# Order of the second half's combine and the late row statistics on VectorE in an mLSTM attention and mixture-of-experts kernel

**Trace summary.** How to read it: one execution, slowest core, us unless ns; L and a number is a source line. 1 busy time by engine, 2 the same in 40 slices (tenths; PEclk the granted TensorE clock), 3 DMA queues, 4 the chain that set the end, 5 groups by cost and what they waited for, 6 DMA issues and landing times.

```text
span 643.7 us, 13886 instructions
## 1 busy us (share of the span) xinstructions
PE 566.8 (88%) x3613; PEld 469.2 (73%) x3613; DVE 430.6 (67%) x883; ACT 344.5 (54%) x769; POOL 336.6 (52%) x312
## 2 busy tenths in 40 slices
PE   3778889989999963549999999999999999999993
PEld 1334677878787852438888888888888888888882
DVE  4564476778777777926676666766667666676672
ACT  3446446777777768024555545455455555545541
POOL 5423133554636445033656666666566566566653
PEclk9889887999999985559999999999999999999998
DMA  7875227777777789334667666666666666676662
GB/s 218 265 235 162 58 72 196 188 197 207 219 195 191 209 242 226 52 110 117 164 149 177 168 150 166 173 153 155 174 165 153 173 168 150 165 176 150 155 172 28
DMA packets 75251, 106.99 MB, mean 166 GB/s; under 512 B 13786, under 2 KB 56800, under 8 KB 75200
## 3 DMA queue, kind: packets, MB, share of 16 engines
q1 hardware_dynamic: 47744, 69.47, 39.5%
q0 software_dynamic: 18240, 28.17, 21.1%
q10 hardware_dynamic: 9216, 8.65, 4.0%
HBM read 76.77 MB, written 19.01 MB: 149 GB/s over the span
## 4 chain that ended last, share of the span: by engine, by line
PE 68%; DVE 10%; DMA 7%; issue 5%; ACT 4%; POOL 3%; SPq 2%; ACTq 0%; DVEq 0%; POOLq 0%
PE weighs L1398 5%; PE bank L1430 5%; PE bank L1426 5%; PE weighs L1399 5%; PE bank L1427 5%; PE weighs L1400 5%; PE dots L1398 5%; PE dots L1400 5%; PE dots L1399 5%; PE bank L1413 5%; PE bank L1300 4%; DMA kn<-in_ctx 3%; PE dots L1282 2%; PE bank L1385 2%; DMA out_rows<-x 2%
## 5 line engine op out<-in xcount | busy, mean ns | idle before, releaser
L1190 POOL DMA_INDIRECT out_rows<-ys,index x71 | 150.7, 2123 | 114.1 <-DVE ys L1064 80.9
L1181 POOL DMA_INDIRECT xg<-token_table,index x71 | 71.2, 1003 | 43.2 <-DVE index L1029 18.9
L1047 DVE TENSOR_TENSOR htl<-bank,hth 128x512 fp32r<-128x512 f32 x71 | 49.1, 692 | 60.2 <-ACT hth L699 60.2
L1069 DVE TENSOR_TENSOR w3l<-w,w3h 128x1024 fp32r<-128x1024 f32 x71 | 86.3, 1216 | 0.4 <-ACT w3h L709 0.4
L1426 PE MATMUL bank<-w3l,hth 128*128 128x256 f32 x284 | 76.5, 302 | 1.3 <-DVE w3l L1069 1.3
L709 ACT CAST w3h<-w 128x1024 fp32r<-128x1024 f32 x71 | 74.8, 1053 | 0.0
L1300 PE MATMUL bank<-aug,c 128*128 128x99 f32 (+2 forms) x512 | 65.1, 282 | 6.6 <-DVE c L860 6.5
L1427 PE MATMUL bank<-w3h,hth 128*128 128x256 f32 x284 | 70.9, 283 | 0.0
L1300 PEld LDWEIGHTS bank<-aug,c 128*128 128x128 f32 x512 | 62.1, 198 | 11.7 <-DVE c L860 10.8
L1064 DVE TENSOR_SCALAR ys<-bank,pc 128x256 f32<-128x256 f32 x71 | 34.3, 484 | 46.5 <-ACT pc L718 35.7
L704 ACT CAST xh<-bank 128x256 fp32r<-128x256 f32 x70 | 26.2, 374 | 67.2 <-PE bank L1385 67.2
(11 more groups left out here) (174 smaller groups left out, 1244.2 us busy)
## 6 DMA issues: line engine op xcount, KB each, us to landing
w<-in_w3T SPq DMA_DIRECT2D x71, 512.0 KB, 3.8
w12l<-in_w12T SPq DMA_DIRECT2D x24, 256.0 KB, 3.7
aug<-in_ctxv SPq DMA_DIRECT2D x16, 264.0 KB, 3.8
w12h<-in_x SPq DMA_DIRECT2D x16, 256.0 KB, 3.7
w12l<-in_ctxT SPq DMA_DIRECT2D x16, 256.0 KB, 4.0
qbd<-w12h SPq DMA_DIRECT2D x64, 64.0 KB
x<-in_x SPq DMA_DIRECT2D x16, 256.0 KB, 3.2
out_rows<-x ACTq DMA_DIRECT2D x16, 256.0 KB, 2.9
```

What stands on the lines that cost most here:

```text
L1047: v.tensor_tensor(HTL[o][:].rearrange("p k s -> p (k s)"), bank[5][:], HTH[o][:].bitcast(F32).rearrange("p k s -> p (k s)"), ALU.subtract) ...
L1069: v.tensor_tensor(W3L[i][:], W3[i][:], W3H[i][:].bitcast(F32), ALU.subtract).then_inc(w3l_ready, 1)
L1181: q.indirect_dma_start(out=XG[x][:], out_offset=None, in_=table, in_offset=bass.IndirectOffsetOnAxis(ap=index[:, j:j + 1], axis=0)).then_i ...
L1190: q.indirect_dma_start(out=out, out_offset=bass.IndirectOffsetOnAxis(ap=index[:, j:j + 1], axis=0), in_=YS[o][:], in_offset=None, compute_ ...
```

**Timings so far.**

| what | value |
|---|---|
| median of 3 runs | 644.21 us (639.84 to 645.26) |
| the profiled execution's own time | 645.55 us |
| its span | 643.7 us |
| PE (TensorE matmul) busy | 566.8 us (88%) |
| VectorE (DVE) busy | 430.6 us (67%) |
| ScalarE (ACT) busy | 344.5 us (54%) |
| GpSimd (POOL) busy | 336.6 us (52%) |
| stretch 110 to 125 us: PE, DVE, ACT, POOL busy | 14.96, 10.89, 11.41, 7.17 us |
| stretch 155 to 170 us: PE, DVE, ACT, POOL busy | 13.35, 11.60, 10.78, 8.69 us |
| granted TensorE clock in both stretches | 1.00 |

**Computes.**

```python
# x, ctx: (16, 256, 256); 8 heads of 32; 8 experts of 512, the best two for each token
def mlstm(q, k, v, igate, fgate):                       # per head
    cs = cumsum(log_sigmoid(fgate))
    log_D = where(tril, cs[:, None] - cs[None, :] + igate[None, :], -inf)
    m = max(log_D, -1)
    C = (q @ (k / sqrt(DH)).T) * exp(log_D - m)
    norm = maximum(abs(sum(C, -1)), exp(-m))
    return C / (norm + 1e-6) @ v

q = layernorm(x)
gates = concat([q, ctx, ctx]) @ kernels + biases
x = x + headnorm(mlstm(q, ctx, ctx, *gates)) * weight   # normalised over each head's 32
t = layernorm(x)
top2, probs = softmax over the two best of t @ gate.T
x = x + sum over the two: prob * (silu(t @ w1) * (t @ w2)) @ w3
```

**Patch.** In each step VectorE runs `combine(1)`, the two multiplications of the second half, ahead of the four instructions of `statistics` (and ahead of their wait for `x2_ready`). The instructions and all other orders stay.

```diff
                     st.then(v.scalar_tensor_tensor(least[:], wden[:], HEAD_EPS, wden[:], ALU.mult, ALU.mult))
-                if late:
-
-                    dve.wait_ge(x2_ready, lb + 1)
-                    statistics(late_steps, lb, X[i][:].rearrange("p c h d -> p c (h d)"), st3, mv3)
                 if has(b, 0):
                     combine(1)
                 if isinstance(b, int) and b == 0:
                     preactivation(1)
                     maxima(1)
+                if late:
+
+                    dve.wait_ge(x2_ready, lb + 1)
+                    statistics(late_steps, lb, X[i][:].rearrange("p c h d -> p c (h d)"), st3, mv3)
                 if post:
 
                     dve.wait_ge(sq_ready, b)
```

**Effect.** Change in run time: +1.3%.

| kernel | median | range | runs |
|---|---|---|---|
| before | 642.46 us | 639.84 to 645.26 | 4 |
| after | 651.5 us | 649.43 to 653.12 | 4 |

The ratio is 1.0132, 95% interval 1.0099 to 1.0165: the change costs about 9 us. The median before is that of four executions; the 644.21 us shown ahead of the prediction is that of the first three. The profiled execution of the kernel after took 652.34 us, with a span of 650.5 us.

A forecast was written before the change was run, and what follows sets the result against it. TensorE was taken as nearly full, with an equally long loop through ScalarE and VectorE binding. Some 14 steps x 0.7 us, about 10 us, less 1 us, added 9 to 644.2 us: 653 us, range 643 to 661 us.

The forecast's parts named there:

- The statistics would come later: Attention steps: with the 1.29 us combine ahead of the statistics, lnv starts about 1.3 us later, moving exponentials, lnz, sc and x2n.
- 0.58 us of the delay would be absorbed: ScalarE's exponentials often waited for TensorE's exponents before, 7.0 us in twelve steps; so the loop grows only about 0.7 us a step.
- a second loop: Attention steps: a loop through ScalarE and VectorE, from x2n around to x2n, is as long as a step and binds.
- The link of the loop: From ScalarE's copy of TOT the loop was said to run through VectorE's chain from wabs to least, then the statistics.
- 14 steps of 0.7 us less 1: Some 14 steps growing 0.7 us make about 10 us; 1 us off where the combine fills statistics' waits for GpSimd.
- TensorE's gain from an earlier C: TensorE's wait for C, 0.26 us a step, could be given back; little of it kept, as the next combine comes later.
- The rival: Follow-ups' rival: later x2n store delays SyncE's load of x, then kn, GpSimd's vw and TensorE; no chance given.

**Why the prediction came out right in size, and which step was wrong.**

The forecast was 653 us (643 to 661), slower by over 1% with a chance of 0.60. It added 9 us to a kernel before of 644.2 us. Measured were 651.5 us against 642.5, 9.0 us more, a ratio of 1.0132. That the sum came out so close is partly luck, as its terms show below.

**The main cause.** In most steps TensorE's second scores are ready about 1 us after VectorE's chain for the previous batch ends with `least`. The old order took the late statistics, 1.15 us, right then, early enough for ScalarE. In the new order VectorE waits 1.06 us for the scores, multiplies for 1.29 us, and takes the statistics after that. ScalarE meets its root, which needs them, ahead of the exponentials, `x2n` and the copy of `TOT` in its queue, and TensorE's next values wait for that copy. This closes a loop of 10.39 us, and the step becomes 10.39 us long, against a mean of 9.98 before; over eleven steps of the traces that is 5.0 us, and the last full step, on the same loop, lost 2.3 us more. Two runs show it. With ScalarE's root moved behind the exponentials and VectorE still in the new order, the shortest steps were 9.78 us and the time 646.1 us; the same move in the old order gave steps of 9.75 us at best and 645.6 us, so that the swap cost nothing measurable there.

**The statistics would come later, and ScalarE's queue would carry the delay on: right, but the delay was put too small.** The prediction said that the root would start about 1.3 us later, by the length of the combine, and that the exponentials and `x2n` behind it would move. ScalarE's wait for the statistics rose from 9.3 to 31.9 us in the twelve steps, 1.9 us a step. The root started 3.34 us behind the end of `least` on the mean, against 1.40 before, since VectorE's wait for the scores came on top of the combine. The Trainium skill, "TensorE: Matmul & The Clock Gate", section "Architectural detail: the array is 16× 32×32, not 1× 128×128", calls the queues of ScalarE and VectorE strictly first in, first out. The trace agrees: in one step of the kernel after the exponents were complete at 152.54, the buffer was read by 151.9, and the exponentials ran at 153.45, right behind the root.

**ScalarE's exponentials waited for TensorE anyway, and 0.58 us of the delay would be absorbed: right in kind.** That wait, 7.0 us before, is gone. From the root to `x2n` ScalarE needed 1.76 us in each step after, against 2.37 to 3.05 us before, 0.9 us less on the mean.

**That a second loop, through the copy, `wabs` to `least`, the statistics and the root, is as long as a step and binds before the change: wrong.** The prediction read this from two joints, a 0.15 us wait behind the copy and a wait for the statistics in eleven of twelve steps. Both waits are real, but waits at two joints do not show that the loop around them has no slack. With the loads of `aug` and `kn` put ahead of the load of `x`, the old order ran its steps in 9.36 us and the whole kernel in 636.1 us, with a chain of waits made of TensorE alone from 150 to 165 us; in the step looked at, the statistics were ready 1.0 us before the root read them. What made the step 9.98 us before was TensorE's own work of about 9.36 us and its waits: 3.4 us for GpSimd's `vw`, behind the late load of `kn`, and 3.1 us for C, in twelve steps. With the loads early neither wait is left.

**The link of the loop was wrong too.** The prediction ran it through VectorE's chain from `wabs` to `least`. In the kernel after that chain ends 1.03 us before the scores in most steps; the loop runs from the copy through TensorE's values and scores.

**The sum, 14 steps of 0.7 us less 1: the total right, the terms not.** The regular steps grew by 0.46 us, not 0.7, since the old step already held time lost to the load of `kn`. In the traces eleven of them make 5.0 us. Another 2.3 us came in the last full step, which takes 12.20 and 12.18 us in the two traces of the kernel after and 9.92 us before: a DMA issue of 1.24 us and a granted clock of 0.63 lay on the new loop. Nothing in the prediction had this. With the loads early in both orders the swap costs about 11 us, 1.07 us in each regular step: the full size shows only where the other limit is out of the way.

**TensorE's gain from an earlier C: rightly put at little.** The combine does start sooner, 0.07 us behind its scores instead of 0.7 us on the mean of ten steps, and TensorE's wait for C, 3.1 us in twelve steps, is gone. But its wait for ScalarE's copy, 8.9 us, came in its place. Where the loads were early, the statistics ahead of the combine left it only 0.15 to 0.30 us behind its scores in most steps, since they filled a gap that was there anyway.

**The rival, that the later store delays the load of kn: no part of what the regular steps lost.** With that load early and VectorE in the new order the steps stayed at 10.39 us. The time fell from 651.5 to 647.5 us, but the same move took 7.0 us off the old order too, so this is no cost that the swap brought.

What stays open: why the DMA issue in the last full step takes 1.24 to 1.30 us in the new order; whether the swap stays free with the root late and the loads early together, as only the one or the other was tried; and how much of the time between executions comes from the granted clock around 75 to 110 us, which was between 0.52 and 1.00 there from run to run.

**What to carry to other kernels.**

Before moving work ahead of a waiting engine's other work, look up when the moved work's inputs are ready: here the combine's scores came about 1 us after VectorE could have started it in most steps, and the statistics had filled that gap at little or no cost. Then follow the pushed-back result into the queue of its reader, and see what unrelated work stands behind it there; moving the reader (ScalarE's root) brought the time from 651.5 to 646.1 us, within about 0.5% of the kernel before. Whether a loop binds is seen only if it is added up around to its own start, with each idle time in it traced to what it waits for: ScalarE's 1.4 us ahead of the square looked like slack and was the landing of its own store; and a second limit that hides part of a cost can also hide a gain: putting two loads ahead of a wait that they did not need gave 7.0 us in the old order.

**What the runs showed of the hardware that was not expected.**

A loop that binds gives itself away by its regularity: steps of 10.39 or 10.40 us, one after the other, where steps limited by TensorE and a load in turn varied between 9.33 and 10.91 us. Even steps do not say which limit it is: with TensorE alone as the limit they were 9.32 to 9.42 us. The issue of one DMA on ScalarE's queue took 0.49 us as a rule, but 1.24 and 1.30 us at the same place of two executions, and in the first of them the ScalarE copy behind it came 0.8 us later; 1.78 us stand once with the copy moved. After 1.68 us of idle time TensorE's granted clock was 0.63 over the next 3.2 us, and sixteen value matmuls took 3.03 us in place of 2.00. The three other long steps that were looked at, 12.18 to 13.58 us, had the same in them: idle times of 1.73, 2.31 and 2.81 us, and granted clocks of 0.50 to 0.67 behind them. The usual idle time of 0.93 us a step left the clock at 1.00. A 256 KB store from ScalarE took 4.8 us from issue to landing in one step with the loads early, and the reuse of its buffer waited for that.
